# Moved transfers, a first context chunk in two parts, and a last token tile in two parts

## What was changed

- `context(1)` is issued after the six `klat` transfers.
- `wo3` (and `wf16` behind it) waits for the first `weighted` product in place of the last `queries`.
- Chunk 0 of batch 0's context is transferred and cast in halves of 256 columns; its first products, by the high part of the weights alone, start on each half as it comes, the low part of the weights after them. There are four warming matmuls in place of five.
- At the end tile 1 is transposed into two banks, and copied, subtracted and multiplied in two halves; VectorE adds tile 0's product to the residual before tile 1's low parts, and makes tile 1's inverse root and bias after them. The inverse root takes four small operations in place of five.

```diff
-WARM = 5
+WARM = 4
             keys(0, 0)
-            context(1)
             for m in range(NK):
                 sp.wait_ge(s_klst_low, m + 1)
                 for r, g, at, n in blocks_of(m):
                     sp.dma_start(bits(klat[at:at + n, :, g, :]), bits(klst[r:r + n, :, m, :])).then_inc(s_klat, 16)
+            context(1)
             sp.wait_ge(s_klat, 16 * 6)
...
-            sp.wait_ge(s_queries, 2 * NQUAD)
+            sp.wait_ge(s_weighted, 1)
             sp.dma_start(wo3[:], A["wob"][:, 24:32, :]).then_inc(s_wo[3], 16)
             sp.dma_start(wf16[:], A["wfT"]).then_inc(s_wf, 16)
...
-            for k in range(KC):
+            act.dma_start(raw[:, 0, 0:TOK], A["ctxT"][0][:, 0, 0:TOK]).then_inc(s_part, 16)
+            act.dma_start(raw[:, 0, TOK:CTX], A["ctxT"][0][:, 0, TOK:CTX]).then_inc(s_ctx[0], 16)
+            for k in range(1, KC):
                 act.dma_start(raw[:, k, :], A["ctxT"][0][:, k, :]).then_inc(s_ctx[k], 16)
-            for k in range(KC):
+            act.wait_ge(s_part, 16)
+            act.copy(hh0[:, 0, 0:TOK], raw[:, 0, 0:TOK]).then_inc(s_part_high, 1)
+            act.wait_ge(s_ctx[0], 16)
+            act.copy(hh0[:, 0, TOK:CTX], raw[:, 0, TOK:CTX]).then_inc(s_ctx_high, 1)
+            for k in range(1, KC):
...
             def first_keys():
+                pe.wait_ge(s_wk_first, 1)
+                pe.wait_ge(s_part_high, 1)
+                for i, r in enumerate((slice(0, TOK), slice(TOK, CTX))):
+                    if i == 1:
+                        pe.wait_ge(s_ctx_high, 1)
+                    for j in range(NK):
+                        pe.matmul(ps[:, kbank(0, 0, j), r], wkh[:, 0, P * j:P * j + P], hh0[:, 0, r], start=(i == 0),
+                                  stop=False, skip_group_check=True)
...
-            for t in range(TT):
-                root(6 + t, t, t + 1)
-                turn_out(2, B_PROJ, x3h, t, t + 1)
+            root(6, 0, 1)
+            turn_out(2, B_PROJ, x3h, 0, 1)
+            root(7, 1, 2)
+            for i in range(2):
+                act.wait_ge(s_xn_turned, 2 * TT + 2 + i)
+                act.copy(x3h[:, 2 * i:2 * i + 2, P:TOK], last_turned(i)).then_inc(s_xnT, 1)
...
+            finish(0)
+            for i in range(2):
+                c = slice(2 * i, 2 * i + 2)
+                dve.wait_ge(s_xnT, 2 * TT + 2 + i)
+                dve.tensor_tensor(x3l[:, c, P:TOK], last_turned(i), x3h[:, c, P:TOK], ALU.subtract).then_inc(s_xnT_low, 1)
+            inverse_root(7, 1, 2)
+            link(dve.tensor_tensor(xs[:, 1, :], xs[:, 1, :], bias[:], ALU.add))
+            finish(1)
```

More of the change, by code:

```diff
@@ L231, in build @@
         s_ctx_high, s_ctx_low = sem("s_ctx_high"), sem("s_ctx_low")
+        s_part, s_part_high, s_wk_first = sem("s_part"), sem("s_part_high"), sem("s_wk_first")
         s_projected = sem("s_projected")
@@ L327, in probs, with last_turned @@
             return pr[:, S * g + first:S * g + last]
+        def last_turned(i):
+            return ps[:, (B_PROJ + 1, B_LAT)[i], 0:TOK].rearrange("p (k c) -> p k c", k=2)
         OPIECES = 1 + OG
@@ L823, in inverse_root @@
                 link(dve.reciprocal(rr, sd))
-                link(dve.tensor_tensor(nt, rr, rr, ALU.mult))
-                link(dve.tensor_tensor(nt, nt, va, ALU.mult))
+                if hi - lo == 1:
+                    link(dve.scalar_tensor_tensor(out=nt, in0=va, scalar=rr, in1=rr, op0=ALU.mult, op1=ALU.mult))
+                else:
+                    link(dve.tensor_tensor(nt, rr, rr, ALU.mult))
+                    link(dve.tensor_tensor(nt, nt, va, ALU.mult))
                 link(dve.tensor_scalar(nt, nt, -0.5, 1.5, ALU.mult, ALU.add))
@@ L859, in _ @@
                 dve.wait_ge(s_wk[k], 16)
-                link(dve.tensor_copy(wkh[:, k, :], wst[:, 0, k, :]))
+                if k == 0:
+                    dve.tensor_copy(wkh[:, k, :], wst[:, 0, k, :]).then_inc(s_wk_first, 1)
+                    dve.wait_ge(s_wk_first, 1)
+                else:
+                    link(dve.tensor_copy(wkh[:, k, :], wst[:, 0, k, :]))
                 dve.tensor_tensor(wkl[:, k, :], wst[:, 0, k, :], wkh[:, k, :], ALU.subtract).then_inc(s_wk_split, 1)
@@ L1177, in _, with finish @@
                 dve.tensor_scalar(va[:, t:t + 1], mv[:, t:t + 1, 1], LN_EPS, None, ALU.add).then_inc(s_var, 1)
[L1178 to L1181, removed]
+                if t == 0:
+                    inverse_root(6, 0, 1)
+                    turn_low(2, B_PROJ, x3h, x3l, 0, 1)
+                    link(dve.tensor_tensor(xs[:, 0, :], xs[:, 0, :], bias[:], ALU.add))
+            def finish(t):
                 dve.wait_ge(s_product, 2 * TT + t + 1)
@@ L1228, in first_keys @@
                         c, o = slice(P * j, P * j + P), ps[:, kbank(0, 0, j), :]
-                        pe.matmul(o, wkh[:, k, c], hh0[:, k, :], start=(k == 0), stop=False)
-                        pe.matmul(o, wkl[:, k, c], hh0[:, k, :], start=False, stop=False)
+                        if k > 0:
+                            pe.matmul(o, wkh[:, k, c], hh0[:, k, :], start=False, stop=False, skip_group_check=True)
+                        pe.matmul(o, wkl[:, k, c], hh0[:, k, :], start=False, stop=False, skip_group_check=True)
                     pe.wait_ge(s_ctx_low, k + 1)
@@ L1233, in first_keys @@
                         c, o = slice(P * j, P * j + P), ps[:, kbank(0, 0, j), :]
-                        mm = pe.matmul(o, wkh[:, k, c], hl0[:, k, :], start=False, stop=(k == KC - 1))
+                        mm = pe.matmul(o, wkh[:, k, c], hl0[:, k, :], start=False, stop=(k == KC - 1),
+                                       skip_group_check=True)
                         if k == KC - 1:
@@ L1597, in _, with feed @@
             pe.wait_ge(s_wf_exact, 1)
[L1598 to L1609, removed]
+            def feed(t, half, k):
+                return pe.matmul(ps[:, B_S + t, :], half[:, k, P * t:P * t + P], wf[:, k, :],
+                                 start=(k == 0 and half is x3h), stop=(k == KC - 1 and half is x3l))
+            pe.wait_ge(s_xnT, 2 * TT + 1)
+            for k in range(KC):
+                feed(0, x3h, k)
+            pe.wait_ge(s_xnT_low, TT + 1)
+            for k in range(KC):
+                mm = feed(0, x3l, k)
+            mm.then_inc(s_product, 1)
+            pe.wait_ge(s_xn, 3 * TT)
+            for k in range(KC):
+                tr = pe.transpose(last_turned(k // 2)[:, k % 2], xn[:, 1, P * k:P * k + P], ident[:])
+                if k % 2:
+                    tr.then_inc(s_xn_turned, 1)
+            for k in range(KC):
+                if k % 2 == 0:
+                    pe.wait_ge(s_xnT, 2 * TT + 2 + k // 2)
+                feed(1, x3h, k)
+            for k in range(KC):
+                if k % 2 == 0:
+                    pe.wait_ge(s_xnT_low, TT + 2 + k // 2)
+                mm = feed(1, x3l, k)
+            mm.then_inc(s_product, 1)
 def lay_out(a):
```

## The program it belongs to

```python
x = x + xattn(layernorm(x), ctx)     # cross attention: 512 context rows per batch, 16 heads on 4 key/value heads of 96
x = x + attn(layernorm(x))           # latent attention: 32 heads, query rank 192, key/value rank 64, causal
x = x + layernorm(x) @ weight.T + bias   # 512 x 512
# in xattn
k = concat([context, latents]) @ Wk.T
v = concat([context, latents]) @ Wv.T
q = latents @ Wq.T
```

## Where the time went without the edit

| what | before |
|---|---|
| time, median of 3 | 355.21 us |
| the profiled execution: its own time / its span | 356.59 / 354.8 us |
| PE busy | 343.3 us (97%) |
| DVE busy | 191.4 us (54%) |
| ACT busy | 129.7 us (37%) |
| POOL busy | 93.2 us (26%) |
| granted TensorE clock, whole span | 1.0 |
| four transfers of `wo`, 2,048 KB each, issue to landing | 8.7 us median |

### One profiled run, no edit

The page is one execution under the profiler, slowest core; times in us unless marked ns, Lnnn a source line. Parts: engine busy times, 40 slices in busy tenths (PEclk is TensorE's granted clock), DMA queues, the critical chain, the costliest instruction groups (busy, mean ns, idle before and its releaser), DMA issues.

```text
span 354.8 us, 6191 instructions
## 1 busy us (share of the span) xinstructions
PE 343.3 (97%) x2345; PEld 299.6 (84%) x2345; DVE 191.4 (54%) x420; ACT 129.7 (37%) x272; POOL 93.2 (26%) x79
## 2 busy tenths in 40 slices
PE   7999899999999999999999999999999999889994
PEld 5899798999999999999999989989877977546583
DVE  3964554434624525435335355246866867876646
ACT  3431223453333324233233346553326433352500
POOL 1454700280320420510500538570000001313000
PEclk9999999999999999999999999999999999999999
DMA  7999343956655244244253475998949300610001
GB/s 241 380 284 232 89 130 123 244 172 170 233 162 157 67 122 127 65 139 109 65 175 81 117 266 128 294 408 334 247 181 396 151 0 2 241 59 0 2 0 59
DMA packets 30488, 57.24 MB, mean 161 GB/s; under 512 B 11008, under 2 KB 14464, under 8 KB 29184
## 3 DMA queue, kind: packets, MB, share of 16 engines
q1 hardware_dynamic: 27920, 54.67, 49.6%
q10 hardware_dynamic: 2544, 2.25, 2.3%
HBM read 37.11 MB, written 4.06 MB: 116 GB/s over the span
## 4 chain that ended last, share of the span: by engine, by line
PE 86%; DVE 7%; DMA 3%; ACT 2%; issue 1%; SPq 0%; ACTq 0%; DVEq 0%
PE ps L1192 59%; PE ps L1319 8%; PE ps L1357 4%; PE ps L1507 4%; PE ps L1331 2%; DMA klat<-klst 2%; PE ps L1485 2%; DMA raw<-in_ctxT 1%; PE ps L1469 1%; PE ps L1470 1%; PE ps L1229 1%; DVE hl L899 1%; PE ps L1412 1%; PE ps L1230 1%; DVE kst L855 1%
## 5 line engine op out<-in xcount | busy, mean ns | idle before, releaser
L477 POOL TENSOR_TENSOR hl<-raw,hh 128x512 fp32r<-128x512 f32 x24 | 31.8, 1342 | 104.1 <-DVE hh L843 104.1
L657 ACT ACTIVATE pr<-ps,small 128x544 f32<-128x544 f32 x32 | 22.9, 715 | 87.1 <-DVE small L932 80.9
L932 DVE TENSOR_REDUCE small<-ps 128x1 f32<-128x544 f32 x32 | 23.1, 723 | 54.6 <-PE ps L1192 54.6
L1192 PE MATMUL ps<-wvh,hh 128*128 128x384 f32 x128 | 44.6, 348 | 0.3 <-ACT v L618 0.2
L1192 PE MATMUL ps<-wvh,hl 128*128 128x384 f32 x128 | 43.0, 336 | 0.0
L1192 PE MATMUL ps<-wvl,hh 128*128 128x384 f32 x128 | 43.0, 336 | 0.0
L1192 PE MATMUL ps<-hh,wkh 128*128 128x512 f32 x84 | 34.0, 405 | 0.3 <-DVE hl L899 0.3
L1319 PE MATMUL ps<-pt,v 128*96 128x128 f32 x256 | 33.2, 272 | 0.0
L1192 PE MATMUL ps<-hl,wkh 128*128 128x512 f32 x84 | 32.9, 391 | 0.0
L1192 PE MATMUL ps<-hh,wkl 128*128 128x512 f32 x84 | 32.8, 390 | 0.0
L1319 PEld LDWEIGHTS ps<-pt,v 128*96 128x96 f32 x256 | 29.7, 163 | 0.1
(11 more groups left out here) (203 smaller groups left out, 753.3 us busy)
## 6 DMA issues: line engine op xcount, KB each, us to landing
wo<-in_wob SPq DMA_DIRECT2D x4, 2048.0 KB, 8.7
raw<-in_ctxT SPq DMA_DIRECT2D x28, 256.0 KB, 4.1
kt<-kst SPq DMA_DIRECT2D x16, 384.0 KB, 4.0
kt<-kst SPq DMA_DIRECT2D x16, 256.0 KB, 3.7
wq<-in_wqT SPq DMA_DIRECT2D x3, 1024.0 KB, 14.7
woxr<-in_woxT SPq DMA_DIRECT2D x3, 1024.0 KB, 9.2
wqb<-in_wqbn SPq DMA_DIRECT2D x1, 3072.0 KB, 11.9
kt<-kst SPq DMA_DIRECT2D x16, 128.0 KB, 4.2
```

The source lines that it names most:

```text
L477: pool.tensor_tensor(hl[par][:, k, :], raw[:, k, :], hh[par][:, k, :], ALU.subtract).then_inc(s_ctx_low, 1)
L657: act.activation(probs(g, 0, KEYS).rearrange("p (a k) -> p a k", a=2), ps[:, sbank(g):sbank(g) + 2, 0:HALF], ACT.Exp, bias=nm[:, g:g + 1], ...
L932: dve.tensor_reduce(nm[:, g:g + 1], ps[:, sbank(g):sbank(g) + 2, 0:HALF], AX.XY, ALU.max, negate=True).then_inc(s_negmax, 1)
L1192: mm = pe.matmul(o, w, m, start=first and i == 0, stop=last and i == 2)
```

## A guess before measuring

TensorE, busy 97% of the span, was taken as the bound, each part worth the standstill it removes: 1.5 + 1.0 + 0.2 + 0.4 = 3.1 us, from 355.2 to 352.1 us, between 350.8 and 353.9.

## Measured

The edit hardly moved the run time (-0.3%).

| | before | after |
|---|---|---|
| time, median of 17 runs each, taken together | 355.57 us | 354.36 us |
| ratio after / before | | 0.997, 95% interval 0.9957 to 0.9982 |
| the profiled execution: its own time / its span | 356.59 / 354.8 us | 356.96 / 355.2 us |
| PE busy | 343.3 us | 344.8 us |

The change wins 1.2 us by the medians, 0.3%, where 3.1 us were forecast. The profiled execution of after is the slowest of its 17, 2.6 us above their median; what follows is what that execution shows, and how much of it counts in the median is for the experiments.

A forecast was written before the change was run, and what follows sets the result against it.

The forecast's parts named there:

- the moved context: Latents' keys land earlier without batch 1's 1 MB in front; TensorE's 1.6 us wait for ScalarE's query tiles goes; counted 1.5 us.
- the moved wo3: First weighted product: TensorE's unexplained 1.4 us stall, taken as an instruction fetch held up by wo3's 2 MB, goes; counted 1.0 us.
- the start: Opening: first keys may end 0.6 us earlier, but TensorE then waits for low value weights; 0.2 us left from ScalarE's value tile.
- the end: Last two additions, 0.75 us each back to back: one moves ahead into a wait, halves give part back; 0.4 us won.
- the chain of the low value weights: Opening: begins with VectorE, ends on GpSimd at 16.2 us; claimed to hardly move, so TensorE waits for it.

## Looking back

### Why the prediction missed

The forecast was a gain of 3.1 us (1.5 for the moved context, 1.0 for the moved wo3, 0.2 at the start, 0.4 at the end) with a range that ended at 353.9 us, 1.3 us of gain; measured were 1.2 us, from 355.57 to 354.36 us, just outside it.

**The start, the step that failed.** The prediction counted the opening as a gain only: the first keys end earlier, the chain of the low value weights "hardly moves", and 0.2 us are won. In place of that the opening loses about 1.5 us by the medians, 2.1 by the ratios. With it alone put back, the changed kernel took 352.87 us, 0.991 of before, where with it it has 354.36 us, 0.997. The main cause is TensorE's wait for the constants. Halving the first context chunk makes five transfers of four on ScalarE's queue. The fourth chunk is issued at 2.63 us in place of 2.15, and its cast begins at 11.05 to 11.56 us in the two traces with halved transfers, at 10.07 to 10.44 in the six without. What of the halving does it, the entry more on the queue (0.48 us of issue) or the smaller pieces, was not separated. The seven constants are issued behind this chunk, and the first transposes of the tokens wait for the last of them: 1.9 us in the changed kernel's profiled execution, from 22.5 to 24.4 us. That execution is the slowest of its 17, and its `bias` took 10.0 us to land against 8.2 to 8.6 in the seven other traces, so 1.9 us is hardly the usual size. But with the changed kernel's first transposes waiting for the identity alone, and its opening otherwise as changed, the time was 353.29 us, 0.9913 of before (0.9893 to 0.9934, against 0.9957 to 0.9982 with the wait): all that putting the opening back won. So the wait is shown as the cause; how its 1.5 us come about in a usual execution is not. The prediction followed TensorE's and GpSimd's rows through the opening, and not what stands behind the changed transfers in their queue: in the trace of before `bias`, issued at 13.08, already landed only at 21.68 us, and the transposes began at 21.69. With the changed kernel's casts and first products left in halves, but chunk 0 brought in one transfer, the fourth cast came at 10.34 us again and TensorE no longer waited for `bias`, but the first chunk's matmuls ran at half pace, and the time was 0.9939 of before.

That queued transfers land this late fits how busy the DMA engines are: from 8 to 22 us, in stretches of 2 us, their share reads 1.02 to 1.12 at 295 to 420 GB/s in the traces of before and after, and `bias`, 128 KB, needs 8.2 to 10.0 us from issue to landing. The Trainium skill, "DMA: Bandwidth & Descriptors", section "Issuing engines are not separate DMA queues", has transfers of the scalar and the sync engine run on the same 16 DMA engines and interleave there. The traces fit this: ScalarE's constants land this late while the 3 MB of query weights from the other queue are in flight, whose three transfers take 11.9 to 18.8 us from issue to landing in the changed kernel. No run took that load away, so that it is the cause is not shown.

**The value weights' chain.** "Hardly moves" was wrong by itself as well (GpSimd ends at 17.45 and 16.96 us in place of 16.21). TensorE waits 0.5 and 0.6 us for the low value weights in these two traces. That this wait would eat up what the earlier first keys win was forecast rightly: with the wait for the constants away, the transposes begin at 21.82 us, against 21.69 before.

**The moved wo3, right in what it wins.** Forecast 1.0 us. With this last quarter of the output weights moved alone, the kernel took 354.17 us against 355.41, 1.2 us less (ratio 0.9953, 0.9933 to 0.9973). In the three traces in which those 2 MB are under way during the first weighted product, TensorE stands still 1.3 to 1.4 us in it without a semaphore, each time ahead of the last of the product's 32 matmuls; in the five where they come after it, never. wo3 lands in time for its first reader. That the stall is a fetch of instructions held up by the transfer was argued, not shown: in the trace of before, one packet of each of the two instruction queues moves between 308 and 309.5 us, while the stall begins at 309.56. The Trainium skill, "Runtime: NRT & Kernel Launch", section "Instruction fetch mechanics", calls crossing a block of instructions "mostly hidden"; if this is one, it was not hidden here, by 1.3 us.

**The moved context, right in mechanism, its size open.** Forecast 1.5 us. With batch 1's context moved alone, the keys of the latents land by 33.5 us in place of 37.6 and TensorE's wait is gone from the trace; the time is 354.79 us, 0.6 us less by the medians, 1.0 by the ratio (0.9973, 0.9956 to 0.9989, that is 0.4 to 1.6 us). The profiled execution's 1.6 us was taken as the size of every execution's wait; the other two traces that have it show 1.6 and 1.1 us.

**The end, right in the trace.** Forecast 0.4 us; from the end of tile 1's centring to the end of the last addition the traces have 3.91 us in place of 4.27, 0.36 less. The split end alone measured 0.2 us (0.9989, 0.9971 to 1.0008), which can't be told from nothing.

Without the start, the forecast would have been 2.9 us, and the three parts together measured 2.5.

### What to carry to other kernels

Splitting a transfer to start sooner puts one more entry ahead of everything that follows on that queue; where the DMA engines are full, price the last transfer behind it and its waiter, not only the engine that gets its first data. A wait for one semaphore on many small loads waits for the last of them: give the one that is needed first its own. If TensorE stands still in a stretch of short matmuls and no semaphore explains it, look at which loads run beside it: here a 2 MB load without urgency, issued behind such a stretch and not beside it, won 1.2 us.

### What the runs showed that was not expected

- TensorE at half pace with a granted clock of 1.00 on record: with the first chunk in one transfer and four warming matmuls, three matmuls of 512 columns took 1.47 us until about 10 us and 0.84 afterwards. The Trainium skill, "TensorE: Matmul & The Clock Gate", section "Seeing it yourself", warns that the clock's events in a profile have been unreliable; this trace agrees, if the half pace is the clock's lower level, which no run here settles. The durations of equal matmuls show the slow stretch where the recorded clock does not.
- One standstill of TensorE of 1.9 us at 22.5 us was followed by 1.2 GHz (granted clock 0.50) from about 25.5 us for some three microseconds: matmuls of 384 columns took 0.52 us there and 0.33 before.
- A load of 128 KB took 8.2 to 10.0 us to land while the DMA engines were full.
